# Loading, transposing, routing and splitting of the first experts' inputs put into one block

### What does this kernel compute?

```python
x = hidden_states.reshape(-1, h)          # (2048, 256)
logits_h = x @ wt.T                       # 8 experts
logits_g = jnp.repeat(g @ wg.T, s, axis=0)  # g is (2, 64), wg (8, 64): one row per batch
scores = softmax((logits_h + logits_g / GE_TEMP) / (1.0 + 1.0 / GE_TEMP))   # GE_TEMP = 1
topk_w, topk_idx = jax.lax.top_k(scores, 2)
topk_w = topk_w / (topk_w.sum(-1, keepdims=True) + 1e-20)
y = sum over the chosen experts of topk_w * ((leaky(x @ w_gate) * (x @ w_up)) @ w_down)
y = y + (leaky(x @ sw_gate) * (x @ sw_up)) @ sw_down      # two shared experts
# then attention on y, a second attention block, and a feed-forward layer with experts
```

### What was edited?

`load_rows`, `transpose_split`, `gated_router_weights` and `routing` of the first experts become one block, `arrive_and_route`. x comes in four transfers of four row tiles each, and each is transposed when it has landed. The three small inputs are issued from ScalarE's queue. The gate's part of the logits is made once for each of the two batches (two matmuls) and added on VectorE, in place of two accumulating matmul passes per row tile. The low halves of the weights are all on VectorE, in between the steps of the routing (`WeightJobs.lo`); ScalarE casts the first four jobs' high halves before its Exp and the others after it. The clears of acc and of the shared experts' W are on GpSimd, in the same block. Semaphore and tile declarations, and the end of the routing, which stays as it was, are left out of the diff.

```diff
--- before.py
+++ after.py
@@ -140,7 +140,7 @@
 
 
     def __init__(self, nc, s, jobs, buffers=2):
-        self.nc, self.jobs, self.begun, self.n = nc, jobs, 0, buffers
+        self.nc, self.jobs, self.begun, self.taken, self.n = nc, jobs, 0, 0, buffers
         if jobs:
             self.stage = s.sb("weight_stage", [P, buffers, 2048], F32)
             self.loaded = [s.sem(f"weights_loaded{i}") for i in range(buffers)]
@@ -166,6 +166,15 @@
             act.wait_ge(self.loaded[n % self.n], 16 * (n // self.n + 1))
             self.nc.scalar.copy(self.jobs[n][1], self.staged(n)).then_inc(self.hi_done, 1)
         self.begun = max(self.begun, end)
+
+    def lo(self, dve, last=None):
+
+        end = len(self.jobs) if last is None else min(last + 1, len(self.jobs))
+        for n in range(self.taken, end):
+            _, hi, lo = self.jobs[n]
+            dve.wait_ge(self.hi_done, n + 1)
+            self.nc.vector.tensor_tensor(lo, self.staged(n), hi, ALU.subtract).then_inc(self.lo_done[n % 2], 1)
+        self.taken = max(self.taken, end)
 
     def lo_even(self, pool):
         for n, (_, hi, lo) in list(enumerate(self.jobs))[0::2]:
@@ -376,36 +385,169 @@
                 sp.wait_ge(stored, 16)
 
 
-def gated_router_weights(nc, k, wt, wr, W):
+def arrive_and_route(nc, k, src, x, jobs, wt, gate, wr, W, acc):
 
     with ExitStack() as stack:
-        s = Scope(nc, stack)
-        ps = s.banks("wt_ps", 1)
-        rows = s.sb("wt_rows", [E, H], F32)
-        loaded = s.sem("wt_loaded")
-        turned = s.sem("wt_turned")
-        hi_done = s.sem("wt_hi_done")
+        s = Scope(nc, stack, "in_")
+        ps = s.banks("turn_ps", 4)
+        pr = s.banks("router_ps", 2)
+        weights = WeightJobs(nc, s, jobs, 4)
...
+        G = TT // 2
         with nc.Block() as block:
             @block.sync
             def _(sp):
-                sp.dma_start(rows[:], wt).then_inc(loaded, 16)
+                for c in range(4):
+                    sp.dma_start(x[:, 4 * c:4 * c + 4, :], src.rearrange("b (t p) h -> p (b t) h", p=P)[:, 4 * c:4 * c + 4, :])\
+                        .then_inc(x_loaded[c], 16)
+                weights.load(sp)
 
             @block.tensor
             def _(pe):
-                pe.wait_ge(loaded, 16)
+                def turn(g):
+                    if g % 2 == 0:
+                        pe.wait_ge(x_loaded[g // 2], 16)
+                    if g >= 4:
+                        pe.wait_ge(lo_done, g - 3)
+                    for kc in range(KC):
+                        for a in range(2):
+                            last = nc.tensor.transpose(ps[:, g % 4, (kc * 2 + a) * P:(kc * 2 + a + 1) * P],
+                                                       x[:, 2 * g + a, kc * P:(kc + 1) * P], k.ident32[:])
+                    last.then_inc(turned, 1)
+
+                pe.wait_ge(small_loaded, 48)
                 for kc in range(KC):
-                    last = nc.tensor.transpose(ps[:, 0, kc * E:(kc + 1) * E], rows[:, kc * P:(kc + 1) * P],
-                                               k.ident32[0:E, 0:E])
-                last.then_inc(turned, 1)
+                    nc.tensor.transpose(pr[:, 1, kc * E:(kc + 1) * E], wrows[:, kc * P:(kc + 1) * P], k.ident32[0:E, 0:E])
+                nc.tensor.transpose(pr[0:64, 1, 32:32 + B], gsb[:], k.ident32[0:B, 0:B])
+                nc.tensor.transpose(pr[0:64, 1, 48:48 + E], wsb[:], k.ident32[0:E, 0:E]).then_inc(small_turned, 1)
+                turn(0)
+                turn(1)
+                pe.wait_ge(gate_ready, 2)
+                pe.wait_ge(router_ready, 1)
+                for b in range(B):
+                    last = nc.tensor.matmul(pr[:, 1, 64 + b * E:64 + (b + 1) * E], gT[:, b, :], wT[:], start=True, stop=True)
+                last.then_inc(gate_made, 1)
+                for g in range(2, G):
+                    turn(g)
+                for tt in range(TT):
+                    pe.wait_ge(lo_done, tt // 2 + 1)
+                    i = 0
+                    for a, b in PRODUCTS:
+                        for kc in range(KC):
+                            last = nc.tensor.matmul(pr[:, 0, tt * E:(tt + 1) * E], k.zT[:, a, kc, tt * P:(tt + 1) * P],
+                                                    wr[:, b, kc, :], start=(i == 0), stop=(i == 5))
+                            i += 1
+                last.then_inc(logits, 1)
+
+            @block.scalar
+            def _(act):
+                act.dma_start(wrows[:], wt).then_inc(small_loaded, 16)
+                act.dma_start(gsb[:], gate[0]).then_inc(small_loaded, 16)
+                act.dma_start(wsb[:], gate[1]).then_inc(small_loaded, 16)
+                for g in range(G):
+                    act.wait_ge(turned, g + 1)
+                    nc.scalar.copy(k.zT[:, HI, :, g * 2 * P:(g + 1) * 2 * P],
+                                   ps[:, g % 4, :].rearrange("p (c t) -> p c t", c=KC)).then_inc(hi_done, 1)
+                weights.hi(act, 3)
+                act.wait_ge(centred, 1)
+                nc.scalar.activation(L[:], L[:], ACT.Exp).then_inc(exps, 1)
+                weights.hi(act)
+
+            @block.gpsimd
+            def _(pool):
+                pool.memset(acc[:], 0.0)
+                pool.memset(W[:, E:GE, :], 1.0)
 
             @block.vector
             def _(dve):
-                nc.vector.memset(W[:, E:GE, :], 1.0)
-                turned_w = ps[:, 0, 0:KC * E].rearrange("p (c e) -> p c e", c=KC)
-                dve.wait_ge(turned, 1)
-                nc.vector.tensor_copy(wr[:, HI, :, :], turned_w).then_inc(hi_done, 1)
-                dve.wait_ge(hi_done, 1)
-                nc.vector.tensor_tensor(wr[:, LO, :, :], turned_w, wr[:, HI, :, :], ALU.subtract)
+                turned_w = pr[:, 1, 0:KC * E].rearrange("p (c e) -> p c e", c=KC)
+                dve.wait_ge(small_turned, 1)
+                nc.vector.tensor_copy(wr[:, HI, :, :], turned_w).then_inc(router_hi, 1)
+                nc.vector.tensor_copy(gT[:], pr[0:64, 1, 32:32 + B].unsqueeze(2).broadcast_to([64, B, P])).then_inc(gate_ready, 1)
+                nc.vector.tensor_copy(wT[:], pr[0:64, 1, 48:48 + E]).then_inc(gate_ready, 1)
+                dve.wait_ge(router_hi, 1)
+                nc.vector.tensor_tensor(wr[:, LO, :, :], turned_w, wr[:, HI, :, :], ALU.subtract).then_inc(router_ready, 1)
+                link = Chain(dve, steps)
+
+                def lo_part(g):
+                    dve.wait_ge(hi_done, g + 1)
+                    nc.vector.tensor_tensor(k.zT[:, LO, :, g * 2 * P:(g + 1) * 2 * P],
+                                            ps[:, g % 4, :].rearrange("p (c t) -> p c t", c=KC),
+                                            k.zT[:, HI, :, g * 2 * P:(g + 1) * 2 * P],
+                                            ALU.subtract).then_inc(lo_done, 1)
+
+                for g in range(3):
+                    lo_part(g)
+                dve.wait_ge(gate_made, 1)
+                link(nc.vector.tensor_scalar(half[:], pr[:, 1, 64:64 + B * E].rearrange("p (b e) -> p b e", b=B),
+                                             0.5, None, ALU.mult))
+                for g in range(3, G):
+                    lo_part(g)
+                weights.lo(dve, 1)
+                wide = lambda c: col[:, c, :].unsqueeze(2).broadcast_to([P, TT, E])
+                dve.wait_ge(logits, 1)
+                for b in range(B):
+                    rows = slice(b * RT, (b + 1) * RT)
+                    nc.vector.scalar_tensor_tensor(
+                        out=L[:, rows, :], in0=pr[:, 0, 0:TT * E].rearrange("p (t e) -> p t e", e=E)[:, rows, :], scalar=0.5,
+                        in1=half[:, b, :].unsqueeze(1).broadcast_to([P, RT, E]), op0=ALU.mult, op1=ALU.add)\
+                        .then_inc(steps, 1)
+                link.n += B
+                dve.wait_ge(steps, link.n)
+                link(nc.vector.tensor_reduce(col[:, 0, :], L[:], X, ALU.max))
+                nc.vector.tensor_tensor(L[:], L[:], wide(0), ALU.subtract).then_inc(centred, 1)
+                weights.lo(dve, 3)
+                dve.wait_ge(exps, 1)
+                link(nc.vector.tensor_reduce(col[:, 1, :], L[:], X, ALU.add))
+                link(nc.vector.reciprocal(col[:, 2, :], col[:, 1, :]))
+                link(nc.vector.tensor_tensor(L[:], L[:], wide(2), ALU.mult))
+                for tt in range(TT):
+                    nc.vector.max(best[:, tt, :], L[:, tt, :]).then_inc(steps, 1)
+                link.n += TT
+                weights.lo(dve, 5)
+                dve.wait_ge(steps, link.n)
+                for tt in range(TT):
+                    nc.vector.max_index(idx[:, tt, :], best[:, tt, :], L[:, tt, :]).then_inc(steps, 1)
+                link.n += TT
+                weights.lo(dve, 7)
+                dve.wait_ge(steps, link.n)
...
+                weights.lo(dve)
 
 
 def gated_experts(nc, k, wg, wu, wd, W, acc):
@@ -429,7 +571,6 @@
         lo_ready = s.sem("prod_lo_ready")
         down_ready = s.sem("down_ready")
```

(61 more changed lines are left out.)

### What does the profiler show before the change?

The page is one execution under the profiler, slowest core; times in us unless marked ns, Lnnn a source line. Parts: engine busy times, 40 slices in busy tenths (PEclk is TensorE's granted clock), DMA queues, the critical chain, the costliest instruction groups (busy, mean ns, idle before and its releaser), DMA issues. The chain is left out here.

```text
span 2238.4 us, 82667 instructions
## 1 busy us (share of the span) xinstructions
PE 1871.0 (84%) x34852; PEld 1536.7 (69%) x34852; DVE 1493.0 (67%) x2878; ACT 1210.3 (54%) x2137; POOL 1162.0 (52%) x1012
## 2 busy tenths in 40 slices
PE   2799649999999999999942486999999706999998
PEld 2455438999999999999942254777677704666665
DVE  3677646677777667777644795998997593444444
ACT  2122225777777667777614476888886341332321
POOL 2122205778888778888701144777774030444443
PEclk9899877999999999999976797999999955999999
DMA  3000165111211111111111043111110130000001
GB/s 108 0 0 0 23 142 86 42 43 45 55 47 41 48 40 48 48 39 35 41 50 52 11 93 97 53 56 39 54 56 1 52 106 1 1 0 0 0 0 38
DMA packets 109471, 94.69 MB, mean 42 GB/s; under 512 B 65000, under 2 KB 85144, under 8 KB 109192
## 3 DMA queue, kind: packets, MB, share of 16 engines
q1 hardware_dynamic: 94360, 61.73, 10.4%
q10 hardware_dynamic: 14832, 28.77, 5.0%
HBM read 47.95 MB, written 14.75 MB: 28 GB/s over the span
## 5 line engine op out<-in xcount | busy, mean ns | idle before, releaser
L1039 POOL TENSOR_TENSOR rel_probs<-rel_prob_full,rel_probs 128x512 f16<-128x512 f32 x512 | 623.0, 1244 | 185.0 <-ACT rel_prob_full L1021 142.8
L1078 DVE TENSOR_TENSOR rel_top<-rel_max_ps,rel_top 128x512 f16<-128x512 f32 x458 | 313.0, 683 | 184.7 <-PE rel_max_ps L896 183.9
L1018 ACT ACTIVATE rel_probs<-rel_score_ps 128x512 f16<-128x512 f32 x448 | 267.6, 597 | 206.9 <-PE rel_score_ps L896 185.7
L896 PE MATMUL rel_score_ps<-rel_step_q_rel,rel_table_windows 97*128 97x32 f16 x8192 | 334.1, 193 | 7.6 <-issue 7.5
L1021 ACT ACTIVATE rel_prob_full<-rel_score_ps 128x512 f32<-128x512 f32 x512 | 303.2, 592 | 7.4 <-PE rel_score_ps L896 0.8
L1822 POOL TENSOR_TENSOR heads_probs<-heads_prob_full,heads_probs 128x512 f16<-128x512 f32 (+3 forms) x256 | 248.6, 993 | 103.0 <-DVE heads_probs L1855 62.8
L896 PEld LDWEIGHTS rel_score_ps<-rel_step_q_rel,rel_table_windows 97*128 97x128 f16 x8192 | 285.2, 100 | 9.5 <-issue 9.3
L2158 POOL TENSOR_TENSOR gelu_parts<-gelu_full,gelu_parts 128x512 f16<-128x512 f32 x128 | 148.1, 1158 | 233.6 <-DVE gelu_parts L2174 233.6
L888 PE MATMUL rel_max_ps<-rel_step_q_key,KT 96*128 96x64 f16 x4192 | 213.4, 194 | 24.8 <-DMA KT<-key_parts 22.7
L1849 DVE TENSOR_TENSOR heads_biased<-heads_ps,heads_toeplitz 128x512 f32<-128x512 f32 (+3 forms) x384 | 197.6, 541 | 41.4 <-PE heads_ps L1741 40.0
L896 PE MATMUL rel_max_ps<-rel_step_q_rel,rel_table_windows 96*128 96x64 f16 x4192 | 213.6, 194 | 0.5 <-issue 0.5
(11 more groups left out here) (348 smaller groups left out, 3525.0 us busy)
## 6 DMA issues: line engine op xcount, KB each, us to landing
rel_table_windows<-RS ACTq DMA_DIRECT2D x67, 395.2 KB, 3.7
unit_queries<-causal_QT SPq DMA_DIRECT2D x16, 512.0 KB, 4.1
heads_toeplitz<-bias_tables SPq DMA_DIRECT2D x16, 512.0 KB, 4.1
heads_q<-unit_queries SPq DMA_DIRECT2D x32, 256.0 KB, 4.3
Q<-query_parts SPq DMA_DIRECT2D x96, 64.0 KB
ln_out_weight_stage<-in_L_ffn_W SPq DMA_DIRECT2D x4, 1024.0 KB, 10.5
ln_ffn_weight_stage<-in_L_ffn_W SPq DMA_DIRECT2D x4, 1024.0 KB, 11.5
x_rows<-in_x SPq DMA_DIRECT2D x1, 2048.0 KB, 8.6
```

The lines of the kernel that those rows point to most:

```text
L896: last = nc.tensor.matmul(cols[:, :, j:j + together], win[0:rows, u, form, x:x + P], moving[0:rows, u, :, j:j + together], start=False, st ...
L1018: nc.scalar.activation(probs[:, HI, rt, :, q * LB:(q + 1) * LB], pz[:, rt % 2, :].rearrange("p (h l) -> p h l", l=LB), ACT.Exp)
L1039: nc.gpsimd.tensor_tensor(probs[:, LO, rt, :, q * LB:(q + 1) * LB], full[:, rt % 4, :].rearrange("p (h l) -> p h l", l=LB), probs[:, HI, r ...
L1078: nc.vector.tensor_tensor(top[:, u % 2, :], pm[:, rt % 2, :], top[:, u % 2, :], ALU.max).then_inc(raw_free, 1)
```

### How fast was the old version?

| | |
|---|---|
| median of three runs | 2233.71 us |
| the profiled execution's own time | 2240.45 us |
| its span | 2238.4 us |
| first expert matmul (`gated_experts`) begins | 71.70 us |
| PE / DVE / ACT / POOL busy | 84% / 67% / 54% / 52% |

### What was expected?

The prediction took the weights to end last in the stage before the first experts, putting the first expert matmul near 38.5 instead of 71.7 us. 2233.7 - 33 = 2200.7; it predicted 2201 us, range 2193 to 2209.

### Faster or slower?

Faster: a run takes 1.6% less time than it did.

The changed kernel takes 2198.94 us, the median of four runs (2196.72 to 2201.68), against 2234.27 us for the kernel before, the median of four (2231.47 to 2234.83). The ratio is 0.984, with a 95% interval of 0.9822 to 0.9857: 35.3 us less.

The account below looks back on a forecast made before the run.

Parts of the forecast that it names:

- The sum: Whole kernel: first expert matmul near 38.5 instead of 71.7, 33 us sooner, so 2233.7 - 33 = 2200.7 us.
- later work is untouched: After the first experts' start: what the stage before it loses should come off the end nearly whole.
- Timing of the rows: Start of the stage: rows land in pieces from about 7 us, transposes behind them, xT split by about 16 to 18.
- the small loads queued behind the rows: Start of the stage: if the small loads queue behind the rows, some 5 us of the gain go.
- The mis-sized term: the router: Router after the transposes: the other 96 matmuls, 5.2 us at the low clock, end near 21 to 23 us.
- The low halves on VectorE: Weight splits in the gaps of the routing: estimated 1.2 us for 1024 columns, 10 us for all ten.
- What ends last: End of the stage: the weights end last; w_down, with the last shared part, is split by 38, first expert matmul near 38.5.
- chain of buffers: Weight loads: each waits for the split of the job four before; w_down loads near 27, lands at 33, cast by 35.
- The gate's part of the logits: Router: the gate's 32 matmul passes (9.5 us) become four.
- The clear of acc: Before the first experts: it ended at 76.1, before VectorE's first product at 77.4, so its move gives nothing.

### Why was the prediction right, and where it was off?

**The main cause.** The gain is work that ran in separate blocks and now runs at the same time. Two kernels lie in a row between before and after: with only the gate's part made once, the first expert matmul moved from 71.70 to 63.33 (8.4 us); with rows, small loads, transposes and routing also in one block and x in four transfers, but the weights in a block of their own behind it, to 55.82 (7.5 us); with the weights in the block too, to 36.72 (19.1 us). The weights' overlap is the largest part, even if some 3.5 of the 19.1 us are due to VectorE making all low halves, an estimate that no run separates. Counted from the other side, the common block without the two smaller parts (the gate's part of the logits made once per batch, and x in four transfers) brings 27.6 of the 35.0 us.

**The sum: 33 us forecast, 35.0 measured at the first expert matmul and 35.3 in the time.** The step that later work is untouched, so that the stage's loss comes off the end whole, held: the medians moved by 35.3 us, and the interval of the ratio leaves room for 32 to 40.

**Timing of the rows.** xT was forecast to be split by 16 to 18 us and was at 17.84. The prediction feared that 5 us would go if the small loads queued behind the rows; they were there at 7.94 and the first transposes ran at 8.35, so that did not happen.

**The mis-sized term: the router.** The prediction gave the 96 router matmuls 5.2 us, their duration before at the low clock, and so let them end at 21 to 23 us. They took 2.6 us and ended at 18.88, and VectorE took up the logits at 19.56. It is tempting to put this to the clock, which was 0.50 before and 1.00 here, but the clock is not the reason. First the group's row and two lines of the timeline of the kernel before, then the same 96 matmuls with the gate's part made once in the kernel before (granted clock 0.50), then in the changed kernel (1.00):

```profile
L275 PE MATMUL gated_router_ps<-wr,xT 128*128 128x8 f16 x96 | 5.2, 171 | 0.7 <-DVE gated_router_wT L295 0.7
```
```profile
50.68 0.32 PE L275 MATMUL gated_router_ps<-wr,xT 128*128 128x8 f16 x6
...
50.93 0.59 PE L279 MATMUL gated_router_ps<-gated_router_wT,gated_router_gT 64*128 64x8 f32 x2
```
```profile
50.95 2.73 PE L279 MATMUL gated_router_ps<-wr,xT 128*128 128x8 f16 x96
```
```profile
16.32 2.56 PE L463 MATMUL in_router_ps<-wr,xT 128*128 128x8 f16 x96
```

The 5.2 us count each tile's six matmuls for 0.32 us, though the gate's passes begin after 0.25; the two groups' rows, 5.2 and 9.5 us, add up to more than the 12.5 us in which both ran. Without the passes between them the 96 took 2.73 us at the same low clock, and the upper clock took off only another 0.17. This is most of the 2 us by which the gain was underestimated: with x in one transfer, logits 2.7 us later moved the first expert matmul by 2.9. A busy time read where two groups alternate was carried to a place where one of them runs alone.

**The low halves on VectorE.** The estimate was 1.2 us for 1024 columns and 10 us for all ten jobs; measured were 1.22 and 9.1 (four pairs of 1.54 to 1.56 and one of 2.90). That VectorE can carry them all costs little, because sharing them with GpSimd was no help: before, VectorE needed 2.20 us for 256 columns beside GpSimd's 2.18 for 1024; after, alone, 0.42 for 256. The Trainium skill, page "SBUF — State Buffer", section "Who interferes with whom", says that a VectorE instruction with two SBUF inputs contends with a GpSimd instruction that reads SBUF, and that the order of issue decides who blocks; the traces agree: with the weights in a block of their own and shared between the two, GpSimd's split ended at 35.60 and VectorE's short one, begun at 33.74, only at 35.89. The Trainium skill, page "VectorE: DVE Perf Modes", section "The TRN2 errata — SBUF-src ops pay a fixed extra latency per instruction", gives (N+151)/0.96 ns for an f32 tensor_tensor add and 2291 ns measured at 2048; for 1024 the formula makes 1224 ns, an estimate. The traces have 1222 and 2292, here with an f16 operand and result.

**What ends last.** The prediction followed a chain of buffers: w_down loads near 27, lands at 33, is split by 38. The events came as named, 1.3 to 1.8 us earlier each (25.66, 31.35, 36.25), yet the reading that this chain sets the end was only half right. With ten buffers, so that no load waits, w_down was cast 6.6 us sooner and the first expert matmul came only 1.6 us sooner: VectorE, with the routing and ten low halves in one queue, was busy 16.18 of the last 16.7 us. Two limits lie within 1.6 us of each other there, and the prediction named the one that shows a wait.

**The gate's part of the logits.** The prediction counted the 9.5 us of its passes as gone. Made once per batch in the kernel before, it brought 8.4 us. Made per row tile again in the changed kernel, it costs only 4.3 us at the first expert matmul: the router's matmuls take 7.9 us more, but xT is ready 2.1 us sooner, as the two batch matmuls no longer stand in the middle of the transposes, and VectorE no longer leaves the logits waiting for 0.7 us.

**The clear of acc** was forecast to give nothing. No run isolates it, but it could not give anything: on GpSimd it ran from 2.99 to 6.50, and before it ended at 76.1, ahead of VectorE's first product at 77.4.

### What carries over to other kernels?

Look for stretches in which an engine does nothing until a block ends while its inputs are long there. What can be gained is at most the sum of the blocks less the longest queue of any one engine, read by putting each block's busy time into one list per engine. Here that bound is 46 us: the blocks took 68.7 and VectorE, the fullest, is busy for 22.6 in the changed kernel. Only 35.0 were gained, since VectorE's weights and routing had to wait for rows, transposes and logits. Before adding buffers for a wait that shows, ask what else the waiting engine had to do at that time: removing the wait of 1.1 us at the end of VectorE's full queue brought 1.6 us. Take the duration of short matmuls from rows in which they run in the order in which they will run: 96 of them count 5.2 us in a row where they alternate with other passes, and take 2.7 us by themselves at the same clock.

### What was not expected?

The relative attention, the same 25512 TensorE instructions in all eight traces, took between 898.9 and 915.8 us. Its stretch in the changed kernel, and in the kernel with the weights in a block of their own:

```profile
296.70:1196.40 899.70, 812.92 (x25512) 790.36 (x25512) 621.45 (x1033) 596.06 (x1077) 628.52 (x516) 0.94 0.19 48
```
```profile
317.70:1233.50 915.80, 826.45 (x25512) 800.88 (x25512) 625.20 (x1033) 595.78 (x1077) 626.87 (x516) 0.92 0.19 47
```

VectorE, ScalarE and GpSimd were busy equally long to within 1%; TensorE was busy 13.5 us longer, at a granted clock of 0.92 instead of 0.94. Why the clock was lower in some executions stays open. It makes the time of one execution uncertain by more than the smaller parts of this change are worth. It is also most of the reason why the kernel with ten stage buffers, 1.6 us ahead at the first expert matmul, ended its single run at 2206.52 us, 9.3 us behind the profiled run of the changed kernel: its attention took 908.0 us, 8.3 us more.

The small loads of 8 KB and less, issued from ScalarE's queue right beside 2 MB of rows, were complete 4.0 us after the last issue began (3.94 to 7.94). Alone, before, the last of them took about 1.3 us from its issue at 47.58 to the first use at 48.92.
